# Border states of a graph kernel: every fetch issued by SP, group numbers packed three to a word

### Which function is being tuned?

```python
# N=6250 nodes, F=128, 206250 edges (sorted by dst), 64 relation types
h = relu(layernorm(x))
x = x + layernorm_affine(edge_softmax_attention(h, src, dst, W, attn_l, attn_r) + bias)   # 2 heads
ent = relu(layernorm(x)); agg = ent; out = 0
for _ in range(3):                                     # hops; head = src, tail = dst
    t = agg[tail]; rel = edge_emb[edge_type]
    att = sum((agg[head] @ q_w) * tanh((rel * t) @ k_w), axis=1)
    w = segment_softmax(att, head)
    summed = segment_sum(w[:, None] * rel * t, head)
    agg = summed / max(count(head), 1)
    agg = agg / max(norm(agg), 1e-12)
    out = out + agg + ent
return x + out
```

### What was edited?

Pool fetches no states; SP fetches blocks 0 to 46. The numbers of the last groups are packed on VectorE, three 10-bit fields to a word (block b with b+16 and b+32). SP reads the 16 words into registers once before attention and once before the hops, and at a border cuts the field out by a shift and a mask. `SP_FIRST`, the number of part 1 loads that SP issues at the first place in the pipeline's tail, goes from 2 to 10.

```diff
 LB = -(-NB // 4)
 
 EARLY = 35
+THIRD = NB // 3
+FIELD = (NG - 1).bit_length()
 PARTS = ((0, 18), (18, EARLY), (EARLY, 42), (42, NB))
-POOL_LOADS = (range(0, 8), range(18, 26), range(35, 39), range(42, 44))
-SP_LOADS = (range(8, 18), range(26, 35), range(39, 42), range(44, 47))
-SP_FIRST = 2
+SP_LOADS = (range(0, 18), range(18, 35), range(35, 42), range(42, 47))
+SP_FIRST = 10
 ACT_LOADS = range(47, NB)
 TILES_OF = (range(0, 4), range(4, 8), range(8, 10), range(10, LB))
 LEFTS = ((0, 16), (16, 32), (32, 40), (40, NB))
...
 
                 apart(sp)
                 for b in blocks:
-                    g = sp.value_load(lastg[layer][0:1, b:b + 1], min_val=0, max_val=NG - 1)
+                    g = sp.snap(((ends_at[layer][b % THIRD] >> FIELD * (b // THIRD)) & ((1 << FIELD) - 1)).with_bounds(min_val=0, max_val=NG - 1))
                     sp.dma_start(wide[:, b * SW:(b + 1) * SW], state_d[:, bass.ds(g * SW, SW)]).then_inc(state_in[part], 16)
 
+            ends_at = []
+
+            def read_ends(layer):
+                ends_at.append([sp.value_load(last_three[layer][0:1, i:i + 1], min_val=0, max_val=(1 << 3 * FIELD) - 1) for i in range(THIRD)])
+
             sp.wait_ge(tail_finite, 3 * 16)
+            read_ends(0)
             sp.dma_start(peer_r[:, 0:R, :].rearrange("p a b -> p (a b)"), peers[0][:, 0:2 * R]).then_inc(peers_loaded[0], 16)
             pipeline(sp, None, load_store(0), uses[0])
             sp.wait_ge(sorted_stored, 3 * 16)
...
                 sp.wait_ge(pipes[0]["stored"][i], 16 * BODIES)
             load_states(0, 3, SP_LOADS[3])
 
+            read_ends(1)
             with sp.Fori(0, HOPS) as hop:
 
                 parts = sp.snap(hop * 4)
...
                         ).then_inc(q["gathered"][k % R], 16)
                 return step
 
-            def gather_states(layer, h):
-
-                def stored(bodies):
-                    for i in range(2):
-                        pool.wait_ge(pipes[layer]["stored"][i], 16 * bodies[i] if h is None else pool.snap(h * (16 * BODIES) + 16 * bodies[i]))
-                    apart(pool)
-
-                for part in range(4):
-                    stored(((BODIES - 2, BODIES - 2), (BODIES - 1, BODIES - 1), (BODIES, BODIES - 1), (BODIES, BODIES))[part])
-                    if part == 2 and layer == 1:
-                        pool.wait_ge(pipes[1]["scores_ready"], pool.snap(h * NG + NG))
-                        apart(pool)
-                    for b in POOL_LOADS[part]:
-                        nc.gpsimd.indirect_dma_start(
-                            out=wide[:, b * SW:(b + 1) * SW], out_offset=None, in_=state_d.rearrange("p (g c) -> (p g) c", c=SW),
-                            in_offset=bass.IndirectOffsetOnAxis(ap=last_row[layer][:, b:b + 1], axis=0)).then_inc(state_gathered[part], 16)
-
             pool.wait_ge(feat_stored, 32)
             pool.wait_ge(pipes_free, 1)
             pipeline(pool, None, gather(0), uses[0])
-            gather_states(0, None)
             with pool.Fori(0, HOPS) as hop:
                 pool.wait_ge(agg_stored, pool.snap(hop * 64 + 64))
                 pool.wait_ge(aggT_ready, pool.snap(hop * LB + 4))
                 pool.wait_ge(xs_done, pool.snap(hop * 4 + 1))
                 apart(pool)
                 pipeline(pool, hop, gather(1), uses[1])
-                gather_states(1, hop)
 
         @block.tensor
         def _(pe):
...
 
                 def square_of(part):
                     lo, hi = PARTS[part]
-                    pooled = 16 * len(POOL_LOADS[part])
-                    loaded = 16 * (hi - lo) - pooled
+                    loaded = 16 * (hi - lo)
                     act.wait_ge(state_in[part], act.snap(hop * loaded + 2 * loaded))
-                    act.wait_ge(state_gathered[part], act.snap(hop * pooled + 2 * pooled))
                     apart(act)
                     nc.scalar.activation(square[part % 2][:, 0:hi - lo, :], state[:, lo:hi, 0:F], ACT.Square).then_inc(sheet_made, 1)
 
...
                 do(V.tensor_tensor(start, end, n_groups, ALU.subtract))
                 do(V.tensor_tensor(first_window, first_window, start, ALU.subtract))
                 do(V.tensor_scalar(lastg[s][:], end, -1.0, None, ALU.add))
-                do(V.tensor_scalar(upto_last, end, 1.0, first_row[:, 0:1], ALU.subtract, ALU.add))
-                do(V.tensor_copy(last_row[s][:], upto_last))
+                do(V.tensor_scalar(last_three[s][:], lastg[s][:, 2 * THIRD:3 * THIRD], FIELD, None, ALU.logical_shift_left))
+                do(V.tensor_tensor(last_three[s][:], last_three[s][:], lastg[s][:, THIRD:2 * THIRD], ALU.bitwise_or))
+                do(V.tensor_scalar(last_three[s][:], last_three[s][:], FIELD, None, ALU.logical_shift_left))
+                do(V.tensor_tensor(last_three[s][:], last_three[s][:], lastg[s][:, 0:THIRD], ALU.bitwise_or))
 
                 for c, r in ((0, start), (1, end), (2, first_window)):
                     do(V.tensor_tensor(upto_last[0:NB], r[0:NB], ident[0:NB, 0:NB], ALU.mult))
...
             def average(part):
 
                 lo, hi = PARTS[part]
-                dve.wait_ge(state_in[part], 16 * (hi - lo - len(POOL_LOADS[part])))
-                dve.wait_ge(state_gathered[part], 16 * len(POOL_LOADS[part]))
+                dve.wait_ge(state_in[part], 16 * (hi - lo))
                 do(V.tensor_scalar(stat[0][:, lo:hi, :], st[:, lo:hi, :, FH], 1e-30, None, ALU.max))
                 do(V.reciprocal(stat[1][:, lo:hi, :], stat[0][:, lo:hi, :]))
                 for h in range(HEADS):
```

More of the change, by code:

```diff
@@ L200, in gnn_kernel @@
         lastg = [sb(f"lastg{s}", [P, NB], I32) for s in range(2)]
-        last_row = [sb(f"last_row{s}", [P, NB], I32) for s in range(2)]
+        last_three = [sb(f"last_three{s}", [P, THIRD], I32) for s in range(2)]
         unsorted = sb("unsorted", [P, 1], I32)
@@ L218, in gnn_kernel @@
         colid = sb("colid", [P, P])
-        first_row = sb("first_row", [P, 1])
         offset_rows = sb("offset_rows", [NB, P])
@@ L382, in gnn_kernel @@
         state_in = [sem(f"state_in{i}") for i in range(4)]
-        state_gathered = [sem(f"state_gathered{i}") for i in range(4)]
         scale_ready = sem("scale_ready")
@@ L1248, in _ @@
             dve.wait_ge(rowid_made, 1)
-            V.tensor_scalar(first_row[:], rowid[:, 0:1], float(NG), None, ALU.mult)
             V.tensor_tensor(ident[:], rowid[:], colid[:], ALU.is_equal)
@@ L1808, in lengths @@
                     lo, hi = PARTS[part]
-                    pooled = 16 * len(POOL_LOADS[part])
-                    loaded = 16 * (hi - lo) - pooled
+                    loaded = 16 * (hi - lo)
                     dve.wait_ge(state_in[part], dve.snap(hop * loaded + 2 * loaded))
-                    dve.wait_ge(state_gathered[part], dve.snap(hop * pooled + 2 * pooled))
                     apart(dve)
```

### What does the profiler show before the change?

How to read it: one execution, slowest core, us unless ns; L and a number is a source line. 1 busy time by engine, 2 the same in 40 slices (tenths; PEclk the granted TensorE clock), 3 DMA queues, 4 the chain that set the end, 5 groups by cost and what they waited for, 6 DMA issues and landing times.

```text
span 9528.0 us, 269696 instructions
## 1 busy us (share of the span) xinstructions
PE 7968.0 (84%) x61105; PEld 6902.6 (72%) x61105; DVE 7743.0 (81%) x33665; ACT 7495.8 (79%) x24462; POOL 6838.5 (72%) x7069
## 2 busy tenths in 40 slices
PE   7967777777777888888887888888887888888887
PEld 6856666666665777777776777777776777777776
DVE  8989999999997777777777777777776777777776
ACT  6749999999987777777777777777776777777776
POOL 2447777777775777777776777777776777777776
PEclk9989999999998999999999999999998999999999
DMA  2014444444444555555555555555555555555555
GB/s 55 5 47 106 110 108 108 108 108 110 107 111 135 158 160 157 161 155 161 156 160 164 158 159 157 161 155 161 157 159 163 159 159 157 161 155 162 157 159 147
DMA packets 1127106, 1308.98 MB, mean 137 GB/s; under 512 B 446660, under 2 KB 840730, under 8 KB 1126716
## 3 DMA queue, kind: packets, MB, share of 16 engines
q1 hardware_dynamic: 896038, 843.26, 28.7%
q0 software_dynamic: 229264, 460.98, 19.1%
q10 hardware_dynamic: 1670, 3.16, 0.1%
HBM read 1041.61 MB, written 261.38 MB: 137 GB/s over the span
## 4 chain that ended last, share of the span: by engine, by line
PE 34%; DMA 22%; issue 16%; DVE 12%; POOL 10%; ACT 4%; SPq 1%; DVEq 1%; POOLq 0%; ACTq 0%
PE bank L782 26%; DMA agg<-agg_d,arena 19%; POOL agg L744 10%; PE bank L959 3%; PE bank L944 3%; PE bank L912 2%; DVE agg L1690 2%; DVE arena L1789 2%; DVE agg L1680 2%; ACT arena L1100 2%; DMA agg<-feat_d,arena 1%; ACT arena L1180 1%; DVE arena L1766 1%; DMA edges_by_source<-agg,run_at 1%; DVE arena L1670 1%
## 5 line engine op out<-in xcount | busy, mean ns | idle before, releaser
L744 POOL DMA_INDIRECT agg<-agg_d,arena x5124 | 4871.4, 951 | 1686.3 <-issue 1371.8
L1789 DVE TENSOR_TENSOR arena<-agg,bank 128x256 f32<-128x256 f32 x2562 | 1078.8, 421 | 1404.4 <-DMA agg<-agg_d,arena 1181.6
L782 PE MATMUL bank<-arena 128*128 128x129 f32 x10248 | 1762.0, 295 | 303.1 <-ACT arena L1180 296.6
L744 POOL DMA_INDIRECT agg<-feat_d,arena x1708 | 1624.3, 951 | 531.0 <-issue 411.7
L782 PEld LDWEIGHTS bank<-arena 128*128 128x128 f32 x10248 | 1378.5, 195 | 430.1 <-issue 405.2
L1176 ACT ACTIVATE arena<-arena 128x1 f32<-128x1 f32 x2562 | 755.3, 295 | 1156.0 <-DVE arena L1654 1125.3
L782 PE MATMUL bank<-tmp,wide 128*128 128x256 f32 x5124 | 1578.4, 391 | 5.2 <-DMA wide<-left_d 5.2
L782 PE MATMUL bank<-tmp,kw_s 128*128 128x256 f32 x5124 | 1568.0, 388 | 0.1
L959 PE MATMUL bank<-ident,arena 128*128 128x128 f32 x5124 | 1029.2, 283 | 512.6 <-DVE arena L1789 510.2
L959 PEld LDWEIGHTS bank<-ident,arena 128*128 128x128 f32 x5124 | 695.3, 144 | 937.9 <-DVE arena L1789 717.1
L1171 ACT ACTIVATE arena<-agg,arena 128x256 f32<-128x256 f32 x2562 | 1341.7, 524 | 18.0 <-DVE arena L1782 12.3
(11 more groups left out here) (250 smaller groups left out, 16244.7 us busy)
## 6 DMA issues: line engine op xcount, KB each, us to landing
state_d<-arena SPq DMA_DIRECT2D x488, 455.0 KB
arena<-key_d SPq DMA_DIRECT2D x489, 448.0 KB
arena<-type_d SPq DMA_DIRECT2D x367, 448.0 KB
wide<-left_d SPq DMA_DIRECT2D x2562, 64.0 KB
agg<-agg_d,arena POOLq DMA_INDIRECT x5124
agg<-feat_d,arena POOLq DMA_INDIRECT x1708
arena<-er_d SPq DMA_DIRECT2D x854, 1.0 KB
arena<-peers SPq DMA_DIRECT2D x489, 7.0 KB
```

Of the source, the lines that this page charges most:

```text
L744: nc.gpsimd.indirect_dma_start(out=rows_r[:, k % R, c, 0:width], out_offset=None, in_=table, in_offset=bass.IndirectOffsetOnAxis(ap=peer_r ...
L782: return nc.tensor.matmul(out, lhsT, rhs, start=start, stop=stop)
L1789: V.tensor_tensor(val_r[:, j % R, :, 0:F], rows_r[:, j % R, :, 0:F], bank[0][:, 0:G].rearrange("p (c f) -> p c f", c=2), ALU.mult).then_in ...
```

### How fast was the old version?

| | |
|---|---|
| time, median of 3 | 9528.93 us (9524.03 to 9532.22) |
| span of the profiled execution | 9528.0 us |
| TensorE busy | 7968.0 us (84%) |
| VectorE busy | 7743.0 us (81%) |
| ScalarE busy | 7495.8 us (79%) |
| Pool busy | 6838.5 us (72%) |
| `wide<-state_d` issued by SP / Pool / ScalarE | 100 / 88 / 8 |

### Did it help?

The kernel needs nearly the same time, 0.16% less.

The changed kernel takes 9513.27 us (median of 20 runs, 9508.11 to 9518.05) against 9528.82 us of the kernel before (20 runs, 9522.77 to 9534.29): a ratio of 0.9984, 95% interval 0.9977 to 0.999. That is 15.6 us, clear of noise, but 10 us less than the 26 us that were forecast.

The account below looks back on a forecast made before the run. The prediction took VectorE's wait for Pool's part 1 fetches at the hop borders as the bound, with SP's pace deciding once it replaces Pool: 9529 - 24 - 3 - 2 + 3 = 9503 us, range 9491 to 9523.

Parts of the forecast that it names:

- the pace expected of SP: SP's loads of states at the borders: 0.58 us each, the issue and 0.24 us of register work, against 1.05 before.
- the step on which most of it rested: Borders after the three hops: VectorE's wait for Pool's fetches of part 1 goes away, 24.4 us together.
- goes whole: Border after a hop: part 1 is in at 7282.1, VectorE ended part 0 at 7284.8, so no wait stays.
- all that follows: After each hop: transposes, matmuls, stores and the next hop's start hang behind VectorE's wait for part 1, 24.4 us together.
- the 16 reads SP makes ahead of attention cost 3 us: Ahead of attention: the reads into registers delay SP there, counted as a loss of 3 us.
- the border after attention gives 2 us: Border after the attention layer: the change may give 2 us there.
- ScalarE's squares of part 1 give 1 us a hop: Hop borders: ScalarE's squares of part 1 come earlier too, worth perhaps 1 us a hop, 3 us in the sum.
- The slower way: Words read again or register work longer: loads cost 1.0 us, part 1 lands 3 us later, 9548 us; slower 0.08.

### Why was the prediction right or wrong?

The forecast was 9503 us with a range of 9491 to 9523; measured were 9513.27. The direction and the range held, and nearly so the pace expected of SP; the gain of 26 us (0.27%) came out at 15.6 (0.16%), since the step on which most of it rested failed.

**The kernel is faster because SP's loads got cheaper: right, with the pace put a little too low.** It was put at 0.58 us a load; 28 loads took 17.63 us, 0.63 each, against 1.05 before. The 49 states come back in four parts, and after each hop VectorE had stood still for part 1 (blocks 18 to 34) until Pool had fetched its share; this wait fell from 7.86, 8.99 and 7.57 us to 1.39, 0.89 and 1.27. That the pace pays, and not the relief of Pool, was shown with the numbers read from memory for each load again and Pool still without fetches: 1.10 us a load, 9581.15 us, 53.7 us slower than the kernel before it. The change also lets SP issue ten instead of two of part 1's loads at its first place for them; what that adds was not tried by itself.

**That this wait "goes whole", 24.4 us, and that "all that follows" hangs behind it alone: wrong, and this is the main cause of the missing 10 us.** The wait did nearly go (3.55 us of it stayed), but 13.84 us came back at once as a new one (4.76, 4.76 and 4.32 us), for ScalarE's square root. The prediction looked at the loads of part 1 alone and took no account of the pipeline's last store, which stands in SP's program behind 42 loads and goes out 8.4 us after VectorE has drained the pipeline (5.5 us in the kernel before, where Pool issued part of the loads). Two things wait for it: ScalarE's own two loads, which stand in its program ahead of the square roots, and the loads of part 3. In the kernel before, that store had landed by the time Pool's part 1 was in; with part 1 there 9.5 us sooner after the drain (4.6 us behind it instead of 14.1) it became the next bound. With ScalarE's two loads given to SP, the square root's wait went, but ScalarE then stood 7.48 us for part 3, of which SP now fetched seven states behind the store, and the time stayed (9512.23 us). With the same loads and only part 2's seven put behind the store, the wait for the square root was gone, the time fell to 9505.15 us, 22.0 us under the kernel before it, and the three stretches of VectorE from its first work on the states to the first sum of the results became 6.5 us shorter together (91.86 to 85.34; 104.03 before the change): the store's place cost 6.4 of the missing 10 us.

The Trainium skill (DMA: Bandwidth & Descriptors, Anatomy of one DMA — SWDGE (gpsimd) path) says that the DMA engines don't wait on semaphores: a wait is done by the sequencer of the engine that issues, before the transfer goes out. This trace agrees: ScalarE, with two loads to issue, did no work for 7.29 us at the border after hop two and issued them 3.9 us after SP had issued the store (7281.52 against 7277.60), though the square root behind them needed nothing of those loads.

**That the 16 reads SP makes ahead of attention cost 3 us: fits, as far as the runs can tell.** They put SP's first load some 12.6 us later. Made while SP stood idle they left 9509.45 us, 18.0 us under the kernel before against 15.6; this difference of 2.4 us is smaller than the intervals. The same edit on the kernel in which SP fetches all 49 states took it from 9512.23 to 9508.47 us, 3.8 us.

**That the border after attention gives 2 us: about right; that ScalarE's squares of part 1 give 1 us a hop: the amount came, from another part.** After attention VectorE's wait of 2.89 us for part 1 is gone in the trace. The squares of part 1 gave nothing: after each hop VectorE waits 1.61 us for them as before. Those of part 0 gave about that much instead, which was not foreseen: 1.48 to 1.72 us of waiting before, 0.34 after.

**The slower way, a load that still costs 1.0 us, did not come about, and was right in kind but too small:** with 1.10 us a load the time was 9581 us and not 9548. Each hop border was put 3 us longer than before; it became 13 to 14 longer (48.4 to 48.7 us against 34.2 to 35.6), as part 1 kept VectorE over 14 us and the square root behind the late store another 8.

Putting the store ahead of part 2's loads (6.4 us) and making the reads early (2.4 us) together make up most of the missing 10 us. They were not tried in one kernel, and their sum is worked out from two runs, the second of them not clear of noise; the rest stays open.

### What carries over to other kernels?

When a wait of one engine is taken away, look up what every engine's program holds next and when its inputs come, above all a store at the end of a pipeline that stands behind loads in the same queue: here that was the next bound, and gave 4.3 to 4.8 us of the wait back at each border. A transfer that waits holds whoever issues it, so one in the middle of a compute engine's program holds all that stands behind it, here 6.8 to 7.3 us of ScalarE. And where an engine issues a row of small loads, count what the reading of their addresses costs beside the issue: here 0.42 us against 0.34, and with the numbers held in registers a load went at 0.63 us instead of 1.05.

### What did the runs show of the hardware that was not expected?

SP's register work is cheap beside a read: a shift, a mask and an address step are `ALU_OP` and `FUSED_REGOPS` of 37 to 39 ns each, a read of one number from memory is 267 ns and 147 ns behind it. The reads got no cheaper by standing 16 in a row: the 16 of attention began at 661.5 us, and SP's next transfer went out at 674.06, about 0.78 us for each.
